# VectorE takes mask and leaky rule of fifteen steps in the last two chunks of a graph attention kernel, and TensorE the masks that GpSimd had in the last one

## The diff under test

In chunk 22 VectorE does steps 7, 17, 19, 21 and 23: it adds the mask from PSUM into the SBUF slot and then applies the leaky rule in place. GpSimd keeps its eleven masks there. In chunk 23 VectorE does ten steps so, and GpSimd adds no mask; TensorE adds that of the 14 others. TensorE's next scores wait for VectorE's mask addition (the buffer is then read), not for its leaky operation. The slots of the maxima are spread anew, since VectorE's work per slot counts the new steps.

```diff
-    VE_STEPS = ()
+    POOL_STEPS_OF = {CHUNKS - 1: ()}
+
+    VE_STEPS_OF = {CHUNKS - 2: (7, 17, 19, 21, 23), CHUNKS - 1: (1, 3, 7, 9, 11, 13, 15, 17, 21, 23)}
...
+        def pool_steps(k):
+            return POOL_STEPS_OF.get(k, POOL_STEPS[k % CPG])
+
+        def ve_steps(k):
+            return VE_STEPS_OF.get(k, ())
...
+        LEAKY_WORK = 26
...
         def ve_work(slot):
             i, at = slot // SLOTS, slot % SLOTS
-            return VE_WORK_AT.get(at, 0) * (i > 0) + sum(VE_WORK[kind] for s, kind, _ in own_uses(i) if s == at)
+            leaky_here = LEAKY_WORK * (at % 3 < 2 and at // 3 * 2 + at % 3 in ve_steps(i))
+            return leaky_here + VE_WORK_AT.get(at, 0) * (i > 0) + sum(VE_WORK[kind] for s, kind, _ in own_uses(i) if s == at)
...
+        def scores_read(g):
+
+            done, count = leaky_of(g)
+            return (masked_by_ve if done is leaky_by_ve else done), count
...
-                raw = scores[m, g % 2, :, 0:width(k)]
-                ve.scalar_tensor_tensor(exps[m, g % EXPS, :, 0:width(k)], raw, SLOPE, raw,
-                                        ALU.mult, ALU.max).then_inc(leaky_by_ve, 1)
+                slot, n = exps[m, g % EXPS, :, 0:width(k)], width(k)
+                ve.tensor_tensor(slot, scores[m, g % 2, :, 0:n],
+                                 mask_t[m, k % 2, u // 2, 0:n].rearrange("m (a n) -> m a n", a=1).to_broadcast(
+                                     [rows_of(u // 2), 2, n]), ALU.add).then_inc(masked_by_ve, 1)
+                ve.wait_ge(masked_by_ve, leaky_of(g)[1])
+                ve.scalar_tensor_tensor(slot, slot, SLOPE, slot, ALU.mult, ALU.max).then_inc(leaky_by_ve, 1)
...
-                        pe.wait_ge(*leaky_of(g - 2))
+                        pe.wait_ge(*scores_read(g - 2))
...
-                        if u not in POOL_STEPS[c]:
+                        if u not in pool_steps(k) and u not in ve_steps(k):
                             pe.matmul(into, eye_b[0:rows, 0:rows], mask_t[0:rows, k % 2, mt, 0:n],
                                       start=True, stop=False, skip_group_check=True)
```

More of the change, by code:

```diff
@@ L134, in graph_attention_resnorm @@
         leaky_by_act = sem("leaky_by_act")
+        masked_by_ve = sem("masked_by_ve")
         leaky_by_ve = sem("leaky_by_ve")
@@ L267, in pool_adds @@
         def pool_adds(k, u):
-            return (sum(len(POOL_STEPS[i % CPG]) for i in range(k)) + sum(at <= u for at in POOL_STEPS[k % CPG])
-                    if k >= 0 else 0)
+            return sum(len(pool_steps(i)) for i in range(k)) + sum(at <= u for at in pool_steps(k)) if k >= 0 else 0
         def leaky_of(g):
-            by_ve = len(VE_STEPS) * (g // STEPS) + sum(at <= g % STEPS for at in VE_STEPS)
-            return (leaky_by_ve, by_ve) if g % STEPS in VE_STEPS else (leaky_by_act, g + 1 - by_ve)
+            k, u = g // STEPS, g % STEPS
+            by_ve = sum(len(ve_steps(i)) for i in range(k)) + sum(at <= u for at in ve_steps(k))
+            return (leaky_by_ve, by_ve) if u in ve_steps(k) else (leaky_by_act, g + 1 - by_ve)
+        def scores_read(g):
+            done, count = leaky_of(g)
+            return (masked_by_ve if done is leaky_by_ve else done), count
         parts = (part1, part2, part3)
@@ L543, in _ @@
                 for u in range(STEPS):
-                    if u in POOL_STEPS[k % CPG]:
+                    if u in pool_steps(k):
                         add_mask(k, u)
@@ L573, in exp_pair @@
                     act.wait_ge(*leaky_of(STEPS * k + u))
-                if 2 * mt in POOL_STEPS[k % CPG] or 2 * mt + 1 in POOL_STEPS[k % CPG]:
+                if 2 * mt in pool_steps(k) or 2 * mt + 1 in pool_steps(k):
                     act.wait_ge(mask_added, pool_adds(k, 2 * mt + 1))
@@ L613, in _ @@
                     g, m = STEPS * k + u, slice(0, rows_of(u // 2))
-                    if u not in VE_STEPS:
+                    if u not in ve_steps(k):
                         act.wait_ge(scores_full, g + 1)
@@ L812, in _ @@
                 for slot in range(SLOTS):
-                    if slot % 3 < 2 and slot // 3 * 2 + slot % 3 in VE_STEPS:
+                    if slot == 0 and ve_steps(k):
+                        ve.wait_ge(mask_turned[k % 2], 16 * CT * (k // 2 + 1))
+                    if slot % 3 < 2 and slot // 3 * 2 + slot % 3 in ve_steps(k):
                         leaky(k, slot // 3 * 2 + slot % 3)
@@ L1001, in _ @@
                         last = pe.matmul(into, k_stack[of_stack, p, h, m0:m0 + rows], q_stack[of_stack, p, h, n0:n0 + n],
-                                         start=u in POOL_STEPS[c], stop=not direct, skip_group_check=True)
+                                         start=u in pool_steps(k) or u in ve_steps(k), stop=not direct, skip_group_check=True)
                         if direct:
```

## What the kernel has to compute

```python
feats   = jnp.einsum('bnf,hfo->bhno', h, kernel)
f_self  = jnp.einsum('bnf,hfd->hbnd', h, attention_kernel)
f_other = jnp.einsum('bnf,hfd->hbdn', h, attention_kernel_2)
scores  = jnp.einsum('hbnd,hbdm->hbnm', f_self, f_other)
masked  = a_h * scores
masked  = jnp.where(masked >= 0, masked, 0.2 * masked)      # the leaky rule
masked  = masked / jnp.sqrt(jnp.float32(ATT))
masked  = masked + jnp.where(a_h == 0, -1000000000.0, 0.0)
attn    = jax.nn.softmax(masked, axis=-1)
attn    = attn * jnp.where(a_h == 0, 0.0, 1.0)
y = relu(jnp.einsum('bhnm,bhmo->bhno', attn, feats) + bias)
out = layernorm(x + y)
```

## Baseline

| | |
|---|---|
| time, median of 3 runs | 1117.42 us (1116.77 to 1117.43) |
| profiled execution | 1117.58 us, span 1115.7 us |
| TensorE matmuls busy | 1046.1 us (94%) |
| ScalarE busy | 1036.3 us (93%) |
| GpSimd busy | 874.8 us (78%) |
| VectorE busy | 825.1 us (74%) |
| leaky rule on ScalarE (L619) | 576 instructions, mean 1042 ns |
| Exp on ScalarE (L576) | 288 instructions, mean 1914 ns |
| mask on GpSimd (L456) | 248 instructions, mean 2092 ns |
| mask on TensorE (L996) | 656 instructions, mean 378 ns |

### One profiled run, no edit

One profiled execution on the slowest core, in us unless ns is written; L12 is line 12 of the kernel. 1 busy time (PEld: TensorE's weight loads), 2 busy tenths in 40 slices (PEclk: granted clock), 3 DMA queues, 4 the chain that ended last, 5 costly groups with the idle time before them and its releaser, 6 DMA issues. The chain is left out here.

```text
span 1115.7 us, 17215 instructions
## 1 busy us (share of the span) xinstructions
PE 1046.1 (94%) x5768; PEld 344.6 (31%) x5768; DVE 825.1 (74%) x1921; ACT 1036.3 (93%) x874; POOL 874.8 (78%) x722
## 2 busy tenths in 40 slices
PE   5799999999999999999999999999999999999874
PEld 2122333333333333333333333333333333333211
DVE  5867788787788787887887877887878877777401
ACT  1169999999999999999999999999999999999995
POOL 6554877988878878889779878788788897787673
PEclk7569999999999999999999999999999999999997
DMA  7872663738535466536627385454566365233000
GB/s 187 232 220 72 131 178 93 179 70 206 123 91 153 86 180 157 140 91 152 168 83 180 70 204 134 79 159 96 169 154 147 85 159 146 82 62 69 7 6 14
DMA packets 216744, 139.83 MB, mean 125 GB/s; under 512 B 197360, under 2 KB 198512, under 8 KB 216656
## 3 DMA queue, kind: packets, MB, share of 16 engines
q1 hardware_dynamic: 214176, 137.54, 50.2%
q10 hardware_dynamic: 2480, 1.19, 0.5%
HBM read 78.28 MB, written 3.07 MB: 73 GB/s over the span
## 5 line engine op out<-in xcount | busy, mean ns | idle before, releaser
L456 POOL TENSOR_TENSOR exps<-exps,mask_t 128x1024 f32<-128x1024 f32 (+3 forms) x248 | 518.0, 2092 | 183.9 <-ACT exps L619 178.2
L619 ACT ACTIVATE exps<-scores 128x1024 f32<-128x1024 f32 (+3 forms) x576 | 561.1, 1042 | 38.4 <-PE scores L1004 29.1
L576 ACT ACTIVATE exps<-exps 128x2048 f32<-128x2048 f32 (+3 forms) x288 | 550.9, 1914 | 3.5 <-POOL exps L456 3.0
L652 DVE CUSTOM_DVE_ANT_0 masked_out<-turn,mask 128x1024 bf16<-128x1024 f32 (+1 forms) x368 | 450.1, 1223 | 119.6 <-PE turn L895 110.5
L1001 PE MATMUL scores<-q_stack,k_stack 108*128 108x512 bf16 (+4 forms) x1152 | 395.2, 378 | 10.5 <-ACT exps L619 9.7
L895 PE MATMUL turn<-k_stack,q_stack 96*128 96x512 bf16 (+1 forms) x1128 | 362.2, 387 | 18.1 <-DVE halves L652 11.3
L920 PE MATMUL attended<-exps,values 128*32 128x512 f32 (+3 forms) x2304 | 305.5, 596 | 2.9 <-ACT exps L576 2.9
L661 DVE CUSTOM_DVE_ANT_0 masked_out<-turn,mask 128x476 bf16<-128x476 f32 (+1 forms) x368 | 239.5, 651 | 45.0 <-PE turn L895 39.5
L996 PE MATMUL scores<-mask_t,eye_b 128*128 128x512 bf16 (+3 forms) x656 | 247.9, 378 | 9.8 <-ACT exps L619 8.9
L895 PEld LDWEIGHTS turn<-k_stack,q_stack 96*128 96x128 bf16 (+1 forms) x1128 | 96.9, 100 | 295.5 <-issue 102.2
L1001 PEld LDWEIGHTS scores<-q_stack,k_stack 108*128 108x128 bf16 (+2 forms) x1152 | 106.0, 100 | 177.4 <-ACT exps L619 85.1
(11 more groups left out here) (95 smaller groups left out, 366.0 us busy)
## 6 DMA issues: line engine op xcount, KB each, us to landing
adj_in<-in_adj_dram SPq DMA_DIRECT2D x88, 750.0 KB, 5.3
q_stack<-part SPq DMA_DIRECT2D x192, 46.9 KB, 2.1
k_stack<-part SPq DMA_DIRECT2D x170, 46.9 KB, 2.1
adj_in<-in_adj_dram SPq DMA_DIRECT2D x8, 468.8 KB
x_in<-in_x_dram SPq DMA_DIRECT2D x8, 352.0 KB
residual<-in_x_dram SPq DMA_DIRECT2D x16, 128.0 KB
out_dram<-normed SPq DMA_DIRECT2D x16, 128.0 KB
mask_t<-mask SPq DMA_TRANSPOSE x96, 4.2
```

The costliest lines, as they stand in the source:

```text
L456: gp.tensor_tensor(exps[m, g % EXPS, :, 0:n], exps[m, g % EXPS, :, 0:n], mask_t[m, k % 2, mt, 0:n].rearrange("m (a n) -> m a n", a=1).to_b ...
L576: act.activation(both, both, ACT.Exp, scale=SCALE).then_inc(probs_ready, 1)
L619: act.activation(exps[m, g % EXPS, :, 0:width(k)], scores[m, g % 2, :, 0:width(k)], ACT.Prelu, alpha=SLOPE).then_inc(leaky_by_act, 1)
L652: ve.tensor_tensor_reduce(out=masked_out[n, 0, 0:2 * CHUNK], in0=wide[n, :, :].rearrange("n b m -> n (b m)"), in1=mask[n, k % 2, t, 0:2 * ...
```

## Timing with the edit

Run time went down by 1.1%.

The changed kernel takes 1104.05 us (median of 4 runs, 1103.73 to 1105.54); the kernel before took 1117.1 us beside it. The ratio is 0.9888, 95% interval 0.9876 to 0.9899: 13.05 us less. The profiled execution took 1103.95 us, with a span of 1102.2 us, 13.5 us under the 1115.7 us of before.

What follows compares the result with a forecast made beforehand. ScalarE was taken to set the pace in the last two chunks. Steps taken off it, 8.4 + 4.5 = 12.9 us, less 3.5 us for waits, gave 1117.4 - 9.4 = 1108.0 us, range 1104.8 to 1111.5 us.

Steps and rivals of the forecast that it cites:

- The main cause of the gain: Last two chunks: ten leaky steps of 0.84 us and five of 0.90 us leave ScalarE, 12.9 us, all on the path.
- VectorE's time: Shared pairs: mask and leaky operation 1.15 us each at 952 elements, 2.3 to 2.4 us together, under ScalarE's 2.52 us.
- the deduction of 3.5 us: Last two chunks: 3.5 us of the 12.9 us would not come out, for three places where waits were expected.
- Step 7 of chunk 22 among the maxima: Last chunk but one: step 7 falls among VectorE's maxima, where TensorE has little left; no size of its own.
- The last pair waiting for VectorE: End of last chunk: the last pair must wait for VectorE's leaky operation ahead of the last Exp; no own size.
- The shift copy and the statistics between steps 19 and 21: Last chunk but one: VectorE also has these two jobs, about 1.7 us, more than its slack.
- The way to a slower kernel: Shared pairs: handoff TensorE, VectorE mask, leaky, Exp takes 3.9 us, over 3.37; 15 pairs, near 1123 us; slower: chance 0.04.

## Afterwards

### Why the prediction was wrong

The change took 13.05 us off the kernel, 1117.1 to 1104.05 us; forecast were 9.4 us and 1108.0 us, with 1104.8 us as the lowest time of the range.

**The main cause of the gain** was forecast rightly: in the last two chunks ScalarE is the limit, and ten leaky steps of 0.84 us and five of 0.90 us leave it, 12.9 us in all. ScalarE's stretch from the start of chunk 22 to its last two Exps went from 82.89 to 70.92 us, and ScalarE was still busy for 69.93 us of it. With the last chunk's part alone the kernel took 1107.16 us against 1116.64 us, and the stretch was 73.99 us, 8.4 us of it for the ten steps. With VectorE's steps left out and only the masks moved to TensorE it took 1116.30 us, a ratio of 0.9998: the masks alone bring nothing.

**VectorE's time** was right: 1.15 us estimated for each of its two operations, 1147 and 1150 ns measured, so what VectorE does for a shared pair (two steps, one of them VectorE's) fits under ScalarE's 2.52 us, and that is the distance the trace shows.

**The step that failed is the deduction of 3.5 us** for what would not come out. The stretch lost 11.97 of the 12.9 us, so 0.93 us was the right size; with it the forecast would have been 1105.4 us, inside its range. Its three parts, as the prediction had them:
- Step 7 of chunk 22 among the maxima, where TensorE was said to have little left: no wait. ScalarE's starts there are 0.90 and 1.80 us apart, bare durations.
- The last pair waiting for VectorE: no wait. VectorE's last leaky operation ended at 1088.56 + 1.15 = 1089.71 us, 0.2 us before ScalarE had come to the last Exp.
- The shift copy and the statistics between steps 19 and 21: the two jobs took the 1.7 us that were forecast, and waits came near there, three of 0.4 us, less 0.4 us for an old wait for a GpSimd mask that went. But those two jobs alone do not make them. VectorE's leaky operation, with both inputs in SBUF, and GpSimd's masks take turns; the operation took 2.11 and 1.91 us in place of 1.23. With GpSimd's last three masks of chunk 22 given to TensorE, and copy and statistics left in place, the operations took 1.23 and 1.30 us, the three waits were gone and the stretch was 70.04 us in place of 70.92 us.

The deduction was a guess at lost slack. A shared pair leaves VectorE some 0.2 us, but its result is needed only by an Exp that comes a pair later, and by the timelines that lead paid for the odd jobs; this was not tried by itself.

**The tail was not in the sum.** The deduction put the middle 2.6 us too high; without the tail's 1.3 us the time would, by my estimate from the profiled runs, have been near 1105.3 us, still in the range. From the start of the last two Exps to the end the profiled run took 13.95 us in place of 15.23 us. TensorE's last products and transposes ran at a granted clock of 1.00 (2.4 GHz), which held until about 1096 us; before the change the clock was at 0.50 (1.2 GHz) from about 1103.5 us, ahead of the last product of eight matmuls, which took 1.81 us in place of 1.01 us, and of the four transposes, 1.09 us in place of 0.63 us. This 1.3 us is not shown to be the change's: with chunk 22's steps alone, the last chunk as before, the tail was also 13.95 us, and with all masks of the last chunk on TensorE and no VectorE step 15.42 us. With VectorE's steps in place and GpSimd's masks kept in the last chunk, the transposes took 1.09 us again. In two profiled runs of the change it was 13.95 and 13.98 us. Why the clock falls early or late is open.

The sum with the measured sizes: 12.9 - 0.93 + 1.28 + 0.25 (a difference ahead of chunk 22, where the profiled runs differ by up to 1.2 us) = 13.5 us, the difference of the two spans. The medians differ by 13.05 us.

**The way to a slower kernel** that the prediction named, a chain through VectorE of 3.9 us per shared pair (a figure for which it gave no rows), did not come about: 2.52 us in the last chunk. A loss of another kind appears when GpSimd keeps its masks there: 1113.09 us, with one wait of 4.31 us for GpSimd at the start of the chunk, because GpSimd comes to the chunk's first masks only after its layer norm, and VectorE's operation at up to 2.65 us. So moving the masks to TensorE, worth nothing alone, is what makes VectorE's steps in the last chunk worth their full time.

### What to carry to other kernels

Where one engine runs without a gap and the others have room, a unit of its work is worth its start-to-start distance, not its recorded duration (0.84 us against 1.03 us here). In this kernel it came out almost whole where each shared round of the helper was shorter than the owner's and the third engine, GpSimd, was out of the way. The first condition alone was not enough: with the five steps of chunk 22 alone the stretch lost 0.96 us of 4.5 us. Deduct for waits only what a queue counted engine by engine shows. Before VectorE is given an operation with both inputs in SBUF, see what GpSimd runs in that stretch, and move that first: with the masks of the last chunk left on GpSimd about 9 us of the gain were gone. Only a part of that is the two engines taking turns; the largest wait, 4.31 us, is GpSimd's queue, in which VectorE's operations stretched the layer norm from 2.27 to 3.79 us. Effects that two parts of a change have alone do not add up: the ten steps gave 9.5 us, the five 2.1 us, both together 13.05 us. With the five alone ScalarE waited 1.50 us for a mask of GpSimd at the start of the last chunk, a mask that the whole change gives to TensorE, and 1.35 us where TensorE's clock had fallen.

### What the runs showed of the hardware

- VectorE's scalar-tensor-tensor operation from SBUF (1.15 us at 952 elements) and GpSimd's addition in SBUF (2.00 us) did not run together: up to 2.65 us was recorded for the former, and the wait is inside the recorded duration, so the engine looks busy, not waiting. It works in both directions: GpSimd's 0.20 us instruction took 1.06 us.
- VectorE's addition of PSUM scores and an SBUF mask kept its 1.23 us beside GpSimd.
- TensorE's granted clock fell to 0.50 in one run after a stretch in which it was busy for 0.87 of 2 us, and stayed at 1.00 in two others with 0.81 and 0.87 of 2 us at the same place. The ten runs of the kernel in which it fell (chunk 22's five steps alone) spread over 3.6 us: the four with a mean granted clock of 0.973 or 0.974 took 1112.42 to 1114.09 us, the six with 0.968 to 0.970 took 1114.46 to 1116.06 us. The ten of the kernel in which only the masks were moved spread over 0.6 us, with clocks from 0.969 to 0.997. That the clock makes all of the first spread is not shown.
